# Scatters of three of eight sequences moved into the first experts' stage, with a reordered block table

### What is the reference?

```python
# x = layernorm(x) here, tokens flattened to (8192, 128); E, F = 14, 256
probs = softmax(x @ gate_w.T)
top2_p, top2_i = top_k(probs, 2)
w = top2_p / max(top2_p.sum(-1), 1e-10)
hh = gelu(einsum('nd,edf->nef', x, w1) + b1)
all_out = einsum('nef,efd->ned', hh, w2) + b2
moe_out = w[:, 0:1] * all_out[n, top2_i[:, 0]] + w[:, 1:2] * all_out[n, top2_i[:, 1]]
# then a linear attention layer, and a feed-forward with one of 8 experts per token
```

### What was edited?

Only the first 5 sequences are scattered in `route2`; the 48 scatters of the last 3 are issued by GpSimd inside the first experts' stage. The new table (`early_first`) has 28 groups where the old one had 14: the blocks of each expert that the first 5 sequences fill whole come first, then the rest. At least `SURE` = 27 blocks are of the first kind, so SyncE waits for the late scatters before it loads block 27. VectorE copies the weights of each block in GpSimd's place. What `find_rows` did is done in 8 parts (`move`) between VectorE's blocks, each followed by the next loop of 8 blocks.

```diff
+SOONER = 5
+SURE = (SOONER * T * 2 - E0 * (BT - 1) + BT - 1) // BT
...
+def early_first(nc, dve, c, count, soon, blocks, tabs, temps, MARKS, JUMPS, done, n0):
...
+    base, region, cmp, ge, used, upto, zero, over, past, row = (
+        temps[k] for k in ("base", "region", "cmp", "ge", "used", "upto", "zero", "over", "past", "row"))
+    step(nc.vector.tensor_scalar(base[:, 0:E + 1], c["iota"][:, 0:E + 1], float(REGION), None, ALU.mult))
+    step(nc.vector.tensor_tensor(tabs["tail"][:, :], base[:, 0:E], count, ALU.add))
+    step(nc.vector.memset(zero[:, :], 0.0))
+    step(nc.vector.tensor_scalar(cmp[:, 0:R], c["iota"][:, 0:R], float(BT), None, ALU.mult))
+    er = ge[:, 0:E * R].rearrange("p (e r) -> p e r", r=R)
+    step(nc.vector.tensor_tensor(er, count.unsqueeze(2).broadcast_to([P, E, R]), cmp[:, 0:R].unsqueeze(1).broadcast_to([P, E, R]), ALU.is_gt))
+    step(nc.vector.tensor_reduce(used[:, E:2 * E], er, AX.X, ALU.add))
+    step(nc.vector.tensor_scalar(cmp[:, 0:R], cmp[:, 0:R], float(BT), None, ALU.add))
+    step(nc.vector.tensor_tensor(er, soon.unsqueeze(2).broadcast_to([P, E, R]), cmp[:, 0:R].unsqueeze(1).broadcast_to([P, E, R]), ALU.is_ge))
+    step(nc.vector.tensor_reduce(used[:, 0:E], er, AX.X, ALU.add))
+    step(nc.vector.tensor_tensor(used[:, E:2 * E], used[:, E:2 * E], used[:, 0:E], ALU.subtract))
+    step(nc.vector.tensor_tensor_scan(upto[:, :], used[:, :], zero[:, :], 0.0, ALU.add, ALU.add))
+    step(nc.vector.tensor_copy(region[:, 0:E], base[:, 0:E]))
+    step(nc.vector.tensor_scalar(region[:, E:2 * E], used[:, 0:E], float(BT), None, ALU.mult))
+    step(nc.vector.tensor_tensor(region[:, E:2 * E], region[:, E:2 * E], base[:, 0:E], ALU.add))
+    step(nc.vector.tensor_copy(region[:, 2 * E:2 * E + 1], base[:, E:E + 1]))
+    step(nc.vector.tensor_tensor(over[:, :], region[:, 1:2 * E + 1], region[:, 0:2 * E], ALU.subtract))
+    step(nc.vector.tensor_scalar(zero[:, :], used[:, :], float(BT), None, ALU.mult))
+    step(nc.vector.tensor_tensor(over[:, :], over[:, :], zero[:, :], ALU.subtract))
+    shape = [P, blocks, 2 * E]
+    je = ge[:, 0:blocks * 2 * E].rearrange("p (j e) -> p j e", e=2 * E)
+    step(nc.vector.tensor_tensor(je, c["iota"][:, 0:blocks].unsqueeze(2).broadcast_to(shape),
+                                 upto[:, :].unsqueeze(1).broadcast_to(shape), ALU.is_ge))
+    step(nc.vector.tensor_reduce(past[:, :], je, AX.X, ALU.add))
+    step(nc.vector.tensor_tensor(je, je, over[:, :].unsqueeze(1).broadcast_to(shape), ALU.mult))
+    step(nc.vector.tensor_reduce(row[:, :], je, AX.X, ALU.add))
+    step(nc.vector.scalar_tensor_tensor(out=tabs["row"][:, :], in0=c["iota"][:, 0:blocks], scalar=float(BT), in1=row[:, :],
+                                        op0=ALU.mult, op1=ALU.add))
+    step(nc.vector.tensor_tensor(upto[:, :], upto[:, :], used[:, :], ALU.subtract))
+    step(nc.vector.scalar_tensor_tensor(out=over[:, :], in0=upto[:, :], scalar=float(BT), in1=region[:, 0:2 * E], op0=ALU.mult, op1=ALU.subtract))
+    step(nc.vector.tensor_tensor(JUMPS[:, 0:E - 1], over[:, 1:E], over[:, E:2 * E - 1], ALU.subtract))
+    step(nc.vector.tensor_tensor(JUMPS[:, E - 1:2 * E - 1], over[:, E:2 * E], over[:, 0:E], ALU.subtract))
+    step(nc.vector.tensor_copy(MARKS[:, :], region[:, 1:2 * E]))
+    step(nc.vector.tensor_scalar(row[:, :], past[:, :], float(E), -float(E), ALU.is_ge, ALU.mult))
+    step(nc.vector.tensor_tensor(past[:, :], past[:, :], row[:, :], ALU.add))
+    step(nc.vector.tensor_scalar(tabs["expert"][:, :], past[:, :], float(E - 1), None, ALU.min))
 TAIL_STEPS = 2
...
+def scatter_rows(pool, xs, SLOT, XN, t, k):
+    return pool.indirect_dma_start(xs[:, :], bass.IndirectOffsetOnAxis(ap=SLOT[:, 2 * t + k:2 * t + k + 1], axis=0),
+                                   XN[:, t * D:(t + 1) * D], None)
...
+                if b == SOONER - 1:
+                    nc.vector.tensor_tensor(soon[:, :], pos_ps[:, ST, :], start[:, :], ALU.subtract).then_inc(soon_d, 1)
                 dve.wait_ge(pos_read, b + 1)
                 nc.vector.tensor_reduce(tabs["slotf"][:, b * ST * 2:(b + 1) * ST * 2].rearrange("p (t k) -> p k t", k=2), placed[:, :, :, :],
                                         AX.X, ALU.add).then_inc(places, 1)
+                dve.wait_ge(places, b + 1)
+                nc.vector.tensor_copy(SLOT[:, b * ST * 2:(b + 1) * ST * 2], tabs["slotf"][:, b * ST * 2:(b + 1) * ST * 2]).then_inc(slot_d, 1)
...
-            block_table(nc, dve, c, now[:, :], E0, blocks_of(2, E0), tabs, tabs_d, 1)
-            dve.wait_ge(places, B)
+            dve.wait_ge(soon_d, 1)
+            early_first(nc, dve, c, now[:, :], soon[:, :], blocks, tabs, temps, MARKS, JUMPS, tabs_d, 1)
             dve.wait_ge(slot_d, B)
-            find_rows(nc, dve, tabs, E0, SLOT[:, :], found)
...
-            for b in range(B):
-                pool.wait_ge(places, b + 1)
-                if b >= 2:
-                    pool.wait_ge(rows_out[b % 2], b // 2 * ST * 2 * 16)
-                nc.gpsimd.tensor_copy(slot[b % 2][:, :], tabs["slotf"][:, b * ST * 2:(b + 1) * ST * 2]).then_inc(slot_d, 1)
+            for b in range(SOONER):
                 apart(pool, slot_d, b + 1, passed)
-                for i in range(2):
-                    for t in range(G):
-                        for k in range(2):
-                            n = (i * G + t) * 2 + k
-                            pool.indirect_dma_start(xs[:, :], bass.IndirectOffsetOnAxis(ap=slot[b % 2][:, n:n + 1], axis=0),
-                                                    group_of(XN, 2 * b + i)[:, t, :], None).then_inc(rows_out[b % 2], 16)
+                for t in range(b * ST, (b + 1) * ST):
+                    for k in range(2):
+                        scatter_rows(pool, xs, SLOT, XN, t, k).then_inc(rows_out[b % 2], 16)
             for i in range(2):
-                pool.wait_ge(rows_out[i], B // 2 * ST * 2 * 16)
-def experts(nc, c, name, odd, E, F, act_fn, tabs, blocks, surplus, weights, xs, ys, named):
+                pool.wait_ge(rows_out[i], len(range(i, SOONER, 2)) * ST * 2 * 16)
...
         def add_bias(dve, j, s, q):
-            apart(dve, sent, SENT0 + j - AHEAD + 1, passed)
+            if named:
+                apart(dve, sent, SENT0 + j - AHEAD + 1, passed)
+            else:
+                apart(dve, y_out[s], 1 + q * 16, passed)
...
-                steps(sp, 1, blocks - AHEAD, (0, turned), (AHEAD, load), (-1, used), (-1, store))
+                whole = SURE - AHEAD
+                steps(sp, 1, whole, (0, turned), (AHEAD, load), (-1, used), (-1, store))
+                for i in range(2):
+                    sp.wait_ge(late_out[i], len(range(i, B - SOONER, 2)) * KT * 2 * 16)
+                steps(sp, whole, blocks - AHEAD, (0, turned), (AHEAD, load), (-1, used), (-1, store))
...
             else:
-                for j in range(AHEAD):
-                    take(pool, j, j, 0)
-                steps(pool, 0, blocks - AHEAD, (AHEAD, take), (0, stored))
-                for j in range(blocks - AHEAD, blocks):
-                    stored(pool, j, j % AHEAD, j // AHEAD)
+                for t in range(SOONER * KT, TILES):
+                    for k in range(2):
+                        scatter_rows(pool, xs, rest[0], rest[1], t, k).then_inc(late_out[(t // KT - SOONER) % 2], 16)
+                for s in range(AHEAD):
+                    pool.wait_ge(y_out[s], 1 + len(range(s, blocks, AHEAD)) * 16)
...
-            if named:
-                for j in range(AHEAD):
-                    take(dve, j, j, 0)
+            if not named:
+                for stores in y_out:
+                    dve.sem_inc(stores, 1)
+            for j in range(AHEAD):
+                take(dve, j, j, 0)
             copy_turned(dve, 0, 0, 0)
             copy_turned(dve, 1, 1, 0)
-            if named:
-                steps(dve, 1, blocks - AHEAD + 1, (1, copy_turned), (-1, add_bias), (AHEAD - 1, take))
...
-            else:
-                steps(dve, 1, blocks - 1, (1, copy_turned), (-1, add_bias))
...
+            def move(b):
+                SLOT, XN, MOVED, MARKS, JUMPS = rest
+                part, shape = slice(b * 2 * KT, (b + 1) * 2 * KT), [P, 2 * KT, 2 * E0 - 1]
+                slotf = tabs["slotf"][:, part]
+                nc.vector.tensor_tensor(above[:, :, :], slotf.unsqueeze(2).broadcast_to(shape),
+                                        MARKS[:, :].unsqueeze(1).broadcast_to(shape), ALU.is_ge).then_inc(moved_d, 1)
+                dve.wait_ge(moved_d, 4 * b + 1)
+                nc.vector.tensor_tensor(above[:, :, :], above[:, :, :], JUMPS[:, :].unsqueeze(1).broadcast_to(shape), ALU.mult).then_inc(moved_d, 1)
+                dve.wait_ge(moved_d, 4 * b + 2)
+                nc.vector.tensor_reduce(tabs["moved"][:, part], above[:, :, :], AX.X, ALU.add).then_inc(moved_d, 1)
+                dve.wait_ge(moved_d, 4 * b + 3)
+                nc.vector.tensor_tensor(MOVED[:, part], slotf, tabs["moved"][:, part], ALU.add).then_inc(moved_d, 1)
```

(96 more changed lines are left out.)

### Where does the old version spend its time?

How to read it: one execution, slowest core, us unless ns; L and a number is a source line. 1 busy time by engine, 2 the same in 40 slices (tenths; PEclk the granted TensorE clock), 3 DMA queues, 4 the chain that set the end, 5 groups by cost and what they waited for, 6 DMA issues and landing times. The chain is left out here.

```text
span 2206.1 us, 58282 instructions
## 1 busy us (share of the span) xinstructions
PE 1692.6 (77%) x18607; PEld 1211.7 (55%) x18607; DVE 1406.4 (64%) x3640; ACT 1175.3 (53%) x2283; POOL 1449.0 (66%) x1159
## 2 busy tenths in 40 slices
PE   7978999999999999975540999277777775100997
PEld 3424776777777777755530888144444443000897
DVE  5757888888888888833323344278888886710453
ACT  4626888888888888853220455134444444021343
POOL 0006999999999999945564333688888873064565
PEclk9978999999999999986655999688989897555999
DMA  4753222222222222222311333300000000132232
GB/s 150 248 179 114 64 70 65 65 70 65 70 65 70 66 69 68 77 86 87 99 47 66 110 128 124 121 20 20 20 19 20 18 14 3 41 124 86 83 105 60
DMA packets 158122, 169.72 MB, mean 77 GB/s; under 512 B 39521, under 2 KB 124392, under 8 KB 157960
## 3 DMA queue, kind: packets, MB, share of 16 engines
q1 hardware_dynamic: 143128, 137.02, 20.4%
q0 software_dynamic: 13824, 29.43, 4.2%
q10 hardware_dynamic: 1008, 0.92, 0.1%
HBM read 93.57 MB, written 73.97 MB: 76 GB/s over the span
## 5 line engine op out<-in xcount | busy, mean ns | idle before, releaser
L776 DVE TENSOR_REDUCE halfmax<-p_m 128x1 f32<-128x512 f32 x1024 | 634.4, 677 | 124.9 <-PE p_m L644 124.6
L763 ACT ACTIVATE probs<-p_s,ESCALE 128x512 f32<-128x512 f32 x1024 | 636.1, 689 | 25.6 <-PE p_s L674 12.3
L674 PE MATMUL p_s<-qa,ka 98*32 98x512 f16 x4096 | 498.2, 383 | 10.6 <-DMA qa<-max_lo 7.7
L644 PE MATMUL p_m<-ka,qa 96*32 96x512 f16 x4096 | 484.7, 390 | 12.8 <-DMA vh<-v 12.0
L593 POOL TENSOR_TENSOR sum_p<-sum_p,probs 128x1024 f32<-128x1024 f32 x192 | 456.5, 2378 | 11.0
L681 PE MATMUL p_o<-probs,vh 128*32 128x256 f32 x4096 | 367.1, 380 | 0.3 <-ACT probs L763 0.3
L1633 PE MATMUL ln_p_cum<-ln_kv,c_tri 128*128 128x512 f32 (+1 forms) x384 | 176.0, 605 | 87.7 <-POOL ln_kv L1577 87.7
L644 PEld LDWEIGHTS p_m<-ka,qa 96*32 96x32 f16 x4096 | 161.8, 97 | 112.6 <-DVE halfmax L776 31.5
L674 PEld LDWEIGHTS p_s<-qa,ka 98*32 98x32 f16 x4096 | 175.1, 96 | 78.0 <-ACT probs L763 12.3
L681 PEld LDWEIGHTS p_o<-probs,vh 128*32 128x32 f32 x4096 | 190.1, 111 | 42.2 <-issue 1.5
L1290 ACT ACTIVATE e_h<-e_p_h,e_w 128x256 f32<-128x256 f32 x316 | 127.7, 473 | 159.9 <-PE e_p_h L1269 85.5
(11 more groups left out here) (293 smaller groups left out, 2785.5 us busy)
## 6 DMA issues: line engine op xcount, KB each, us to landing
e_xb<-xs SPq DMA_DIRECT2D x40, 257.0 KB
e_xb<-xs SPq DMA_DIRECT2D x78, 128.0 KB, 2.0
ys<-e_y SPq DMA_DIRECT2D x78, 128.0 KB, 1.9
v<-pj_v SPq DMA_DIRECT2D x8, 1024.0 KB, 5.0
qa<-q SPq DMA_DIRECT2D x64, 128.0 KB, 2.7
ka<-k SPq DMA_DIRECT2D x64, 128.0 KB, 2.7
vh<-v SPq DMA_DIRECT2D x64, 128.0 KB, 2.2
o<-ot SPq DMA_DIRECT2D x64, 128.0 KB
```

The lines of the kernel that those rows point to most:

```text
L644: mm = nc.tensor.matmul(max_bank(s, n)[j * DH0:(j + 1) * DH0, :], qa[s][0:KA, (n // 2) * P + j * DH0:(n // 2) * P + (j + 1) * DH0], ka[s][ ...
L674: mm = nc.tensor.matmul(score_bank(s, k, h)[j * DH0:(j + 1) * DH0, :], ka[s][:, cols], qa[s][:, q], start=True, stop=True, tile_position=( ...
L763: nc.scalar.activation(probs[k][:, h * HALF:(h + 1) * HALF], score_bank(s, k, h)[:, :], ACT.Exp, scale=ESCALE[:, 0:1]).then_inc(probs_d, 1)
L776: nc.vector.reduce_max(halfmax[s % 2][:, n // 2, n % 2:n % 2 + 1], max_bank(s, n)[:, :], AX.X).then_inc(max_read, 1)
```

### What were the times without the change?

| | us |
|---|---|
| median of the runs | 2201.03 |
| the profiled execution, its own time | 2207.79 |
| its span in the trace | 2206.1 |
| GpSimd, 128 scatters of `route2` (L1215), mean of one | 0.987 |
| GpSimd, weight copies of the first experts (L1324, 128x642), mean of one | 0.724 |
| VectorE, weight copies of the second experts (L1324, 128x1156), mean of one | 0.763 |
| VectorE, moving turned rows and adding bias (L1284, L1307), mean of one | 0.425 |

### What was expected?

It took GpSimd's scatters to hold up routing and TensorE to be full in the experts' stage. Experts 31 us sooner, less 17 given back, made 14 us faster: 2187 us, range 2168 to 2208.

### What happened to the run time?

Slower: a run takes 2.2% more time than it did.

| | before | after |
|---|---|---|
| median of 8 runs each, us | 2199.80 | 2246.27 |
| lowest to highest, us | 2192.66 to 2203.36 | 2240.82 to 2252.09 |
| span of the profiled execution, us | 2206.1 | 2239.4 |
| turned rows of block 1 copied at, us of the span | 1214.1 | 1176.4 |
| turned rows of block 78 copied at, us of the span | 1377.8 | 1415.4 |

The kernel became slower: the ratio of the runs is 1.0218, with a 95% interval of 1.0198 to 1.0237 (the two medians alone give 1.0211). The two traces lie 33.3 us apart and the medians 46.5 us; the profiled execution of before, 2207.79 us, is longer than the eight runs of the table and that of after, 2241.15 us, is one of the shorter, so the traces are used for where the time lies, and not for its whole size.

What follows compares the result with a forecast made beforehand.

Steps and rivals of the forecast that it cites:

- Routing is held up by scatters, and leaving out three sequences gains some 22 us there: Routing: without scatters of sequences 5 to 7, VectorE's 15 us wait goes and a similar earlier one in part; 22 us.
- The table takes 17 us behind the last places, so 9 us more are gained: End of routing: only the table remains after the last places, 17 us against 25.7 for the scatters; 9 us less.
- 31 were forecast: Start of the experts' stage: the experts begin about 31 us sooner.
- In the experts' stage the late scatters cost a wait for rows of about 6 us, and beside them VectorE's new loops lose perhaps 3: Experts' stage: scatters last 65 to 70 us against 56 for 27 sure blocks, stall about 6; slower loop reading may cost 3.
- VectorE has room for the weight copies: Experts' stage: VectorE, busy 24.38 of 60 us, can take the weight copies.
- Each move part holds TensorE about 1 us, 8 in all: Experts' stage: each of eight move parts, about 2 us in a row, should hold TensorE about 1 us, 8 in all.
- The prediction's own way to a slower kernel: Routing's unnamed waits not caused by scatters: only 9 us gained, late scatters and split loops cost 20; 2212 us; slower 0.20.

### Why was the prediction wrong?

The main cause of the slowdown: GpSimd's 48 late scatters (those of the last three sequences, moved into the first experts' stage), issued back to back in 61 us, hold up all other engines in the first experts' stage. This costs 50.7 us. With all scatters back in routing and the rest of the change kept, the stage takes 188.3 us in place of 239.0, and the kernel 2225.8 us in place of 2246.27.

- **Routing is held up by scatters, and leaving out three sequences gains some 22 us there: right.** The last places came 27.7 us earlier (1153.96 for 1181.65 us of the span); with the scatters put back they were late again, at 1179.60.
- **The table takes 17 us behind the last places, so 9 us more are gained: right.** VectorE built it from 1154.08 to 1171.76, 17.7 us. The first copy of turned rows came 37.7 us earlier (1176.4 for 1214.1), where 31 were forecast.
- **In the experts' stage the late scatters cost a wait for rows of about 6 us, and beside them VectorE's new loops lose perhaps 3: this step failed.** They cost 50.7 us, and not by a wait for rows: when they were over, SyncE had loaded 8 of the 27 blocks that need none of them. The prediction had read that a stream of scatters stops other engines in routing and counted on its end there as a gain, but it didn't carry the effect to the place where the stream was moved. Between 1187 and 1240 us TensorE began the first product of only two blocks. The trace of before already had the effect on an engine other than VectorE: TensorE had turned sequence 7's rows at 1140.81 us, and ScalarE copied them at 1151.35, 10.5 us later and amid the scatters.

```profile
1138.86 1.95 PE L1010 MATMUL r_p_xT<-c_ident,XN 128*128 128x128 f32 x8
...
1151.35 0.59 ACT L1063 COPY r_xT<-r_p_xT 128x512 f32<-128x512 f32 x1 [15.47 <-remote]
```

- **VectorE has room for the weight copies: right on average.** A copy took 0.50 us, and VectorE was busy 98.07 of 159.50 us behind the scatters. Whether the copies have a part in the 7.9 us named next is not shown.
- **Each move part holds TensorE about 1 us, 8 in all: mis-sized.** TensorE waited 1.80 to 1.82 us for VectorE at each of the eight, 14.5 us in all. With the scatters back in routing, the moves, split loops and weight copies together cost 24.6 us over the 78 blocks (188.3 for 163.7 us): 16.7 at the blocks with a move, and 7.9 spread over the others, for which the prediction had only the 3 us of slower loops, and those beside the scatters. The split of these 7.9 between the loops and the copies stays open.

The prediction's own way to a slower kernel was that scatters don't cause the unnamed waits in routing. It became slower although they do, since the waits moved with the scatters.

The sum by the traces is -37.7 + 50.7 + 24.6 = +37.6 us for the end of the stage; 4.3 us come back behind it (824.0 for 828.3 us from there to the end), for a reason not looked into, and leave the 33.3 us between the traces.

Four other explanations of the 50.7 us were tried. It isn't the first loading of the stage's code: with the stream started only after eight blocks it stalled loops that had already run, and the kernel took 2254.51 us. It isn't the bytes: with all scatters in routing and 48 extra ones of a quarter of the bytes in the stage, the kernel took 51.9 us more than without the extra ones. It isn't a fixed price for each scatter: 48 extra ones of full rows, one after each block, took 4.4 us more in one execution. It isn't VectorE's weight copies meeting GpSimd's scatters as such: they met there as well, and routing was held up before the change with no such copies in it. By these runs the spacing of the scatters matters. One in 1.26 us stops the stage after 8 to 13 us. One in about 1.75 us, in bunches, as with pairs behind each block, still cost 22.9 us of the stage (211.2 for 188.3), and the kernel took 2214.91 us. One in 2.5 us cost no more than runs of one kernel differ by.

What the engines wait for in the stream stays open. The trace shows them late with their inputs ready and names no releaser. Whether it is GpSimd's issuing or the packets that its scatters send was not separated, since the extra scatters of a quarter of the bytes sent as many packets. The Trainium skill, SBUF — State Buffer, section "SBUF: two separate sides", names on the engines' side one pair of ports at which engines block each other, that of VectorE and GpSimd. ScalarE has no part in it, and with the stream started after eight blocks its table load waited 27.40 us, 21.4 of them behind the product that it needed, so that pair doesn't explain this wait.

### What carries over to other kernels?

When work is moved to hide it, ask what it does to its neighbours there: a wait without a named releaser in one stage, that ends when an engine's stream ends, goes with that stream to its new place. Space indirect DMAs issued by GpSimd by a wait on the stage's own progress, and look at how far apart they come out in the timeline. Then ask whether they still end in time: here 48 at one in 2.5 us take about 120 us, and the 27 blocks that need none of them about 65 us at 2.42 us each (an estimate from these runs), so by that estimate this change would pay with a wait for rows instead. A helper of 2 us on the engine that feeds TensorE cost 1.8 us each of the eight times, although that engine was busy for only 98.07 of 159.50 us.

### What did the runs show of the hardware?

An unbroken stream of GpSimd's indirect DMAs, 0.96 us each with 0.30 between, lets other engines run freely for some 8 to 13 us (8 with the stream after eight blocks, 13 in the change). Then ScalarE and VectorE make steps that lie 6 to 28 us apart (up to 32 with rows of 128 bytes), and TensorE with them, until 4 to 6 us after its end (4.3 with the stream after eight blocks, 5.5 in the change, 6.3 with the rows of 128 bytes). It happens in code without loops (routing, where VectorE came 15 us late for sequence 7's logits before the change) and in loops, and with rows of 512 and of 128 bytes alike. Little code was loaded in it; this is the trace's list of queues of the changed kernel from 1170 to 1242 us (packets, MB, share of 16 engines):

```profile
q0 software_dynamic: 1536, 3.15, 13.5%
q1 hardware_dynamic: 1584, 1.44, 6.5%
q8 instruction: 1, 0.02, 0.1%
q14 instruction: 2, 0.02, 0.1%
```

The 16 engines of the DMA were busy about a fifth of the time; with one extra scatter after each block they were busy for 0.41 of it, and nothing stood still. Three packets of code don't show whether one of them was late, but with the stream started after eight blocks the same list has none from 1196 to 1284 us, and the engines waited all the same.
